# A planned graph-and-attention kernel on eight cores: ones rows by GpSimd, orders planned anew

### What is the reference?

```python
def gnn(n, adj, w, bias):                       # n = layernorm(x)
    nbr = adj @ n
    edge = jnp.einsum('ij,ji->i', adj, adj)[:, None]
    return jnp.concatenate((n, nbr, edge), axis=1) @ w + bias
x = x + gnn(layernorm(x), adj, w, bias)
sx = jnp.einsum('bsh,ndh->bnsd', layernorm(x), hl_w) + hl_b[None, :, None, :]
q = jnp.einsum('bnsd,neod->bneso', sx, wq)
k = jnp.einsum('bnsd,nod->bnso', sx, wk)
v = jnp.einsum('bnsd,nod->bnso', sx, wv)
scores = jnp.einsum('bnesd,bntd->bnest', q, k) * d ** 0.5 + causal
qkv = jnp.einsum('bnest,bntd->bnesd', jax.nn.softmax(scores, -1), v)
# softmax gates over the experts, residual, layernorm, fc1, relu, fc2, layernorm, softmax gate over heads
x = x + out
```

### What does the change do?

Three things change. The four ones rows of `keys` are filled by four GpSimd memsets in place of one DMA from the tile `ones`. Every kind of task gets a rank of its own for each of the four groups, where before many shared one. And `schedule()` books the changes between whole and strip matmuls (0.19 us to strips, 0.13 us to whole) in place of a fixed 0.14 us for each `pv` and `sums`; ready tasks that begin within a short reach of the engine's free time are ranked by rank alone, and a change of kind adds to the rank.

```diff
@@ RANKS: 18 kinds of (first, more per group) and one CHAIN -> 84 kinds x 4 groups
-    "chunk": (-2.15, -0.0), "cmax": (2.25, 0), "scores": (1.08, 0.0), "exp": (-14.27, 0.0), "pv": (16.62, 2.29),
...
+    "scores": (27.38, 14.76, 17.1, -3.53), "exp": (-43.42, 2.05, -14.36, 2.2), "pv": (59.43, 12.59, -7.8, 53.15),
+    "add_pair": (-14.71, 45.24, 73.21, 46.35), "sums": (-39.83, 2.13, 12.16, -49.09),
...
+    "store": (32.75, 31.32, -24.5, -6.24), "turn_over": (32.93, -27.58, 32.23, -48.25),
 }
+REACH = {"PE": 0.13, "ACT": 0.11, "DVE": 0.02, "POOL": 0.0}
...
@@ tasks()
-    add(("key_ones",), "SP", 0.0, [("rest_w",)], rank=0.6)
+    for h in range(NH):
+        add(("key_ones", h), "POOL", 1.9, [("key_ones", h - 1)] if h else [], shared=True)
...
-        add(("pv", t), "PE", (4 * n, 0.14), after, claim="O" if k == 0 else None, rank=3.5 + g)
+        add(("pv", t), "PE", (4 * n, 0.02), after, claim="O" if k == 0 else None)
...
-            add(("sums", p), "PE", (4 * n, 0.14), after, rank=3.4 + g)
+            add(("sums", p), "PE", (4 * n, 0.02), after)
...
@@ schedule()
+STRIPED, TO_STRIPS, TO_WHOLE = ("pv", "sums", "col_sum"), 0.19, 0.13
...
-            if best is None or (start, rank) < best[0]:
-                best = (start, rank), name, bank
+            turn = 0.0
+            if on == "PE" and (name[0] in STRIPED) != striped:
+                turn, rank = TO_WHOLE if striped else TO_STRIPS, rank + RANKS["turn_over"][0]
+            key = (max(start, clock[on] + REACH.get(on, 0.0)), rank, start)
+            if best is None or key < best[0]:
+                best = key, name, bank, max(start, clock[on] + turn)
...
@@ build(), SyncE
-                elif kind == "key_ones":
-                    sp.wait_ge(const_steps, 6)
-                    sp.dma_start(keys[KR:KR + 4, :, :].bitcast(F32).rearrange("r h (b c) -> r (h b) c", c=P),
-                                 ones[KR:KR + 4, :].unsqueeze(1).to_broadcast([4, NH * NT, P])).then_inc(key_ones_in, 16)
@@ build(), GpSimd
-                if kind == "bias":
+                if kind == "key_ones":
+                    h = name[1]
+                    pool.memset(keys[KR:KR + 4, h, :].bitcast(F32), 1.0).then_inc(s["key_ones"], 1)
+                    pool.wait_ge(s["key_ones"], h + 1)
+                elif kind == "bias":
@@ build(), TensorE, before each scores
-                    pe.wait_ge(key_ones_in, 16)
+                    pe.wait_ge(s["key_ones"], NH)
```

More of the change, by code:

```diff
@@ new lines @@
+    "edge_sum": (66.84, -0.62, 33.48, -27.04), "nbr": (-11.26, -41.22, 22.23, 25.73),
+    "base": (29.44, -14.39, -21.71, 25.8), "edge_w": (11.8, 7.27, 9.07, 12.52),
[4 rows of a table added]
+    "sxT": (-42.65, -27.29, -23.63, -28.77), "keys": (21.72, 35.79, -2.52, 13.35),
+    "queries": (7.76, -4.71, 21.01, 29.35), "hi_k": (38.92, 20.64, 13.82, 23.82), "lo_k": (2.76, -13.89, 67.57, 25.31),
+    "hi_q": (-5.68, -0.25, -36.58, -7.3), "lo_q": (1.08, 43.47, 17.25, -20.89),
+    "values": (-24.78, 31.09, -39.51, -22.7), "v": (-44.95, 15.34, -37.35, -46.73),
@@ new lines @@
+    "fc2": (-29.93, 19.87, -0.56, 9.41), "fc_out": (-32.26, 27.5, -38.47, -21.85), "back": (20.74, 1.3, 22.72, 4.39),
[3 rows of a table added]
+    "foutT": (-22.06, 7.16, 1.85, 29.03), "fout": (12.2, -55.26, 46.25, -55.57),
+    "out_logits": (76.01, 0.5, -25.56, 40.97), "out_shift": (19.47, -21.24, -43.27, -44.06),
+    "out_exp": (-10.7, -7.11, 15.76, -12.9), "result": (-15.49, 74.45, -27.31, -61.99),
+    "store": (32.75, 31.32, -24.5, -6.24), "turn_over": (32.93, -27.58, 32.23, -48.25),
+}
+REACH = {"PE": 0.13, "ACT": 0.11, "DVE": 0.02, "POOL": 0.0}
@@ L94, in query_group, with group_of @@
+TAIL = ("own_back", "logits", "mix_turn", "gate_shift", "gate_exp", "shared", "centred1", "square1", "var1", "rstd1", "normed1", "fx_turn", "fxT", "nonzero", "fc1", "hidden", "hidden_m", "fc2", "fc_out", "back", "centred2", "square2", "var2", "rstd2", "normed2", "out_turn", "foutT", "fout", "out_logits", "out_shift", "out_exp", "result", "store")
+def group_of(name):
     kind, i = name[0], name[1] if len(name) > 1 else 0
@@ L98, in query_group, with rank_of @@
         return UNITS[i][0]
[L99 to L108, removed]
+    if kind in ("add_pair", "sums"):
+        return TILES[2 * i][0]
+    if kind == "pv":
+        return TILES[i][0]
+    if kind in TAIL:
+        return HG * i + HG - 1
+    return i % NG
+def rank_of(name):
+    kind = name[0] + "_x1" if name[0] in ("rstd", "refine") and name[1] >= NG else name[0]
+    return RANKS[kind][group_of(name)]
 MB = 3.15
+LOADED = ("x", "gnn_w", "rest_w", "block", "strip")
 def tasks():
@@ L118, in add @@
     def add(name, on, us, after=(), claim=None, free=None, rank=1, shared=False):
-        todo[name] = (on, us, list(after), claim, free, shared, rank_of(name, rank))
+        todo[name] = (on, us, list(after), claim, free, shared, rank if name[0] in LOADED else rank_of(name))
     for i in range(WARM):
-        add(("warm", i), "PE", (GW, 0.0), [("warm", i - 1)] if i else [], rank=9)
+        add(("warm", i), "PE", (GW, 0.0), [("warm", i - 1)] if i else [])
     for g in range(NG):
@@ L146, in tasks @@
         before = lambda kind: [(kind, g - 1)] if g else []
[L147 to L152, removed]
@@ L153, in tasks @@
-        add(("turn", g), "PE", (2 * GW, 0.05), [("xn", g), ("xn_b", g)] + before("turn"), claim="ANY", rank=2)
+        add(("stats1", g), "DVE", 1.3, [("x", g)] + before("stats1"))
+        add(("rstd", g), "ACT", 0.56, [("stats1", g)] + before("rstd"))
+        add(("refine", g), "DVE", 0.78, [("rstd", g)], shared=True)
+        add(("xn", g), "DVE", 0.64, [("refine", g)] + before("xn"), shared=True)
+        add(("xn_b", g), "ACT", 0.9, [("refine", g)] + before("xn_b"))
+        add(("bias", g), "POOL", 1.3, [("xn", g), ("xn_b", g), ("gnn_w",)] + before("bias"), shared=True)
@@ L154, in tasks @@
+        add(("turn", g), "PE", (2 * GW, 0.05), [("xn", g), ("xn_b", g)] + before("turn"), claim="ANY")
         add(("xnT", g), "ACT", 0.62, [("turn", g)] + before("base"), free=("turn", g))
-        add(("zero", g), "PE", (GW, 0.05), before("cols"), claim="E", rank=0)
-        add(("cols", g), "ACT", 0.62, [("col_sum", g, q) for q in range(g, NG)] + before("edge_w"), free=("zero", g), rank=0)
+        add(("zero", g), "PE", (GW, 0.05), before("cols"), claim="E")
+        add(("cols", g), "ACT", 0.62, [("col_sum", g, q) for q in range(g, NG)] + before("edge_w"), free=("zero", g))
@@ L158, in tasks @@
         add(("edge_sum", g), "DVE", 1.55, [("edge", og, j) for og, j in EDGES if og <= g and j // GT == g] + [("bias", g)],
             rank=0, shared=True)
[L160 to L168, removed]
@@ L169, in tasks @@
-        add(("norm", g), "PE", (2 * GW, 0.05), [("xn2", g), ("xn2_b", g)], claim="ANY", rank=0)
-        add(("xn2T", g), "ACT", 0.62, [("norm", g)] + before("features"), free=("norm", g), rank=0)
-        add(("features", g), "PE", (4 * GW, 0.05), [("xn2T", g), ("rest_w",)], claim="ANY", rank=0)
+        add(("nbr", g), "ACT", 0.62, [("acc", g, BLOCKS - 1)] + before("group"), free=("acc", g, 0))
+        add(("base", g), "PE", (4 * GW, 0.05), [("xnT", g), ("gnn_w",)] + before("base"), claim="M0")
@@ new lines, in tasks @@
+        add(("edge_w", g), "PE", (4 * GW, 0.05), [("cols", g), ("base", g)])
+        add(("group", g), "PE", (4 * GW, 0.05), [("nbr", g), ("base", g)])
+        add(("x1", g), "DVE", 2.04, [("group", g), ("edge_sum", g), ("edge_w", g)], free=("base", g))
+        add(("rstd", NG + g), "ACT", 0.56, [("x1", g), ("rstd", NG + g - 1)])
+        add(("refine", NG + g), "DVE", 0.78, [("rstd", NG + g)], shared=True)
+        add(("xn2", g), "DVE", 0.64, [("refine", NG + g)] + ([("norm", g - 2)] if g > 1 else []), shared=True)
@@ L172, in tasks @@
+        add(("xn2_b", g), "ACT", 0.9, [("refine", NG + g)] + ([("norm", g - 2)] if g > 1 else []))
+        add(("norm", g), "PE", (2 * GW, 0.05), [("xn2", g), ("xn2_b", g)], claim="ANY")
+        add(("xn2T", g), "ACT", 0.62, [("norm", g)] + before("features"), free=("norm", g))
+        add(("features", g), "PE", (4 * GW, 0.05), [("xn2T", g), ("rest_w",)], claim="ANY")
         add(("sxT", g), "ACT", 1.0, [("features", g)] + before("keys") + before("values") + before("queries"),
-            free=("features", g), rank=0)
@@ L174, in tasks @@
-        add(("keys", g), "PE", (4 * GW, 0.05), [("sxT", g)], claim="ANY", rank=0)
-        add(("queries", g), "PE", (2 * GW, 0.45), [("sxT", g)], claim="ANY", rank=0)
+            free=("features", g))
+        add(("keys", g), "PE", (4 * GW, 0.05), [("sxT", g)], claim="ANY")
+        add(("queries", g), "PE", (2 * GW, 0.45), [("sxT", g)], claim="ANY")
         for n in range(NH):
[L177 to L180, removed]
@@ L181, in tasks @@
-        add(("values", g), "PE", (4 * GW, 0.05), [("sxT", g)], claim="ANY", rank=0.2)
-        add(("v", g), "ACT", 0.62, [("values", g)], free=("values", g), rank=0.2)
```

(59 more changed lines are left out.)

41 lines of the change are left out of this document (24 added, 17 removed), and 10 rows, old and new, of the table RANKS.

### Where does the old version spend its time?

One profiled execution on the slowest core, in us unless ns is written; L12 is line 12 of the kernel. 1 busy time (PEld: TensorE's weight loads), 2 busy tenths in 40 slices (PEclk: granted clock), 3 DMA queues, 4 the chain that ended last, 5 costly groups with the idle time before them and its releaser, 6 DMA issues.

```text
span 243.9 us, 4003 instructions; the slowest of 8 cores (240.5 to 243.9 us)
## 1 busy us (share of the span) xinstructions
PE 219.4 (90%) x1345; PEld 118.7 (49%) x1345; DVE 157.4 (65%) x436; ACT 105.3 (43%) x232; POOL 46.2 (19%) x36
## 2 busy tenths in 40 slices
PE   6679999849999969999999799999999949999882
PEld 2244426314366435576547466556665525456330
DVE  2558763742789359683977979888856661574734
ACT  2313201311934492354923479654523815750121
POOL 2042200000000000000000433454423253761000
PEclk9858999997999997999999999999986967999998
DMA  6999999999999959600000000000000000000000
GB/s 176 258 304 319 331 326 265 273 210 288 340 262 327 314 142 248 226 24 3 0 1 0 19 0 3 1 3 0 0 3 0 3 0 1 3 3 13 0 0 11
DMA packets 12552, 28.66 MB, mean 117 GB/s; under 512 B 1396, under 2 KB 4084, under 8 KB 12532
## 3 DMA queue, kind: packets, MB, share of 16 engines
q1 hardware_dynamic: 12532, 28.40, 39.3%
HBM read 28.01 MB, written 0.26 MB: 116 GB/s over the span
## 4 chain that ended last, share of the span: by engine, by line
PE 58%; DMA 23%; DVE 11%; ACT 3%; issue 3%; SPq 2%; POOLq 0%; DVEq 0%; ACTq 0%
DMA strips<-adj_rows 19%; PE bank_A L1012 14%; PE bank_O L1125 7%; DMA pack<-weights 4%; PE bank_O L1134 4%; PE bank_S L1091 3%; PE bank_S L1112 3%; PE bank_E L1112 2%; PE bank_A L1112 2%; PE bank_A L1091 2%; PE bank_E L1026 2%; DVE newton L629 1%; PE bank_M L998 1%; DVE newton L628 1%; PE bank_M L1112 1%
## 5 line engine op out<-in xcount | busy, mean ns | idle before, releaser
L1012 PE MATMUL bank_A<-blocks,xn 128*128 128x512 f32 x128 | 65.2, 639 | 4.0 <-DMA blocks<-adj_turned 4.0
L607 POOL TENSOR_TENSOR probs<-probs 128x1024 f32<-128x1024 f32 (+2 forms) x20 | 38.5, 1930 | 150.6 <-PE bank_O L1125 132.5
L659 DVE CUSTOM_DVE_ANT_0 strips<-strips,blocks 128x512 f32<-128x512 f32 (+3 forms) x40 | 24.7, 636 | 21.9 <-DMA strips<-adj_rows 18.6
L1012 PEld LDWEIGHTS bank_A<-blocks,xn 128*128 128x128 f32 x128 | 24.1, 202 | 27.8 <-issue 19.5
L708 DVE TENSOR_REDUCE chunk_max<-bank_S 128x1 f32<-128x512 f32 (+1 forms) x35 | 21.6, 624 | 8.7 <-PE bank_S L1091 8.5
L1125 PE MATMUL bank_O<-probs,v_all 128*32 128x256 f32 (+3 forms) x320 | 24.6, 379 | 0.5 <-ACT row_sums L920 0.5
L933 ACT ACTIVATE probs<-bank_S 128x512 f32<-128x512 f32 (+3 forms) x28 | 14.7, 530 | 13.1 <-PE bank_S L1112 10.0
L902 ACT ACTIVATE keys<-bank_S 32x512 fp32r<-32x512 f32 x24 | 14.1, 588 | 12.2 <-PE bank_S L1063 11.9
L1091 PE MATMUL bank_S<-keys,queries 96*128 96x512 f32 (+1 forms) x35 | 16.6, 474 | 0.0
L933 ACT ACTIVATE probs<-bank_E 128x512 f32<-128x512 f32 (+3 forms) x19 | 9.6, 506 | 16.1 <-PE bank_E L1112 16.0
L933 ACT ACTIVATE probs<-bank_A 128x512 f32<-128x512 f32 (+3 forms) x23 | 12.4, 541 | 6.4 <-PE bank_A L1112 4.0
(11 more groups left out here) (223 smaller groups left out, 363.7 us busy)
## 6 DMA issues: line engine op xcount, KB each, us to landing
blocks<-adj_turned SPq DMA_DIRECT2D x32, 512.0 KB, 13.4
strips<-adj_rows SPq DMA_DIRECT2D x28, 256.0 KB, 13.9
x<-x_tokens SPq DMA_DIRECT2D x4, 256.0 KB, 8.4
strips<-adj_rows SPq DMA_DIRECT2D x4, 192.0 KB, 14.1
pack<-weights SPq DMA_DIRECT2D x1, 653.5 KB, 17.3
strips<-adj_rows SPq DMA_DIRECT2D x4, 128.0 KB, 14.4
pack<-weights SPq DMA_DIRECT2D x1, 320.0 KB, 10.0
strips<-adj_rows SPq DMA_DIRECT2D x4, 64.0 KB, 14.1
```

Of the source, the lines that this page charges most:

```text
L607: pool.tensor_tensor(total, total, more, ALU.add).then_inc(s["add_pair"], 1)
L659: dve.tensor_tensor_reduce(out=strip, in0=strip, in1=blocks[:, n % BLOCK_RING, j % BLOCK_TILES, cols], scale=1.0, scalar=0.0, op0=ALU.mult ...
L1012: last = pe.matmul(bank[:], xn[:, first + j, :], blocks[:, n % BLOCK_RING, j, :], start=i == 0 and j == 0, stop=i == BLOCKS - 1 and j == B ...
```

### How fast was the old version?

| what | before |
|---|---|
| time, median of 3 runs | 244.96 us (244.94 to 248.7) |
| the profiled execution | 245.74 us |
| its span, slowest core (fastest) | 243.9 us (240.5) |
| TensorE busy | 219.4 us (90%) |
| VectorE, ScalarE, GpSimd busy | 157.4, 105.3, 46.2 us |
| mean granted TensorE clock, core 6 | 0.933 |
| HBM read | 28.01 MB |

### What did the forecast say?

The prediction took TensorE to bound the kernel from about 100 us, when transfers are nearly done, to about 220 us. Its sum was 245.0 - 4.5 - 1.4 + 1.5, or 240.6 us, 8 times in 10 between 235.0 and 246.0 us.

### Faster or slower?

The edit saved 4.7% of the run time.

| | before | after |
|---|---|---|
| time, median of 4 runs each | 245.11 us | 233.52 us (233.2 to 233.97) |
| ratio, 95% interval | 1 | 0.9531 (0.9509 to 0.9552) |
| span of the profiled execution, slowest core (fastest) | 243.9 us (240.5) | 231.7 us (228.9) |
| TensorE busy | 219.4 us | 207.8 us |
| mean granted clock by core | 0.933 to 0.972 | 0.979 to 0.989 |

The account below looks back on a forecast made before the run.

Parts of the forecast that it names:

- the wait and the lower clock: First half's tail, better ordered among the last group's scores, may take 1 to 2 us off the 3.09 us wait and lower clock.
- The ones rows: Filling these rows of `keys` lies off TensorE's path either way, and the dropped transfer was small; no gain counted.
- the four early memsets: On GpSimd, which has nothing to do before the biases, so they are free.
- The joined strips: In pv and sums, a quarter of 60 batches join a neighbour, at about 0.3 us a run: 15 x 0.3 is 4.5 us.
- The 1.5 us taken back: Allowance for held batches making exp and GpSimd pair sums wait, and for the new order in the transfer-bound first 100 us.
- The slower way that the prediction named: One more late block or held probability tile idles TensorE 3 us twice, halved clock behind: 251 us; slower by over 2%, chance 0.12.
- The last tail: The last half's serial tail of some 24 us, beginning at about 220 us, does not shorten.

### Why was the prediction wrong?

The prediction was 240.6 us, with 235.0 to 246.0 us as its range and more chance for within 2% than for faster. The time was 233.5 us. Three things in the kernel before held it up: a wait of TensorE behind the first half's tail with a lower clock after it, a small transfer in the way of the adjacency blocks, and strip matmuls that stood alone. With these three mended in the kernel before and nothing else, it took 234.3 us against 245.2 us. The prediction put the second at nothing and the first far too low; its price for the third was right.

1. **TensorE stood in its queue behind the first half's tail: the largest part for the typical core.** Two operations of VectorE on 128 x 4 numbers took 2.32 and 2.26 us in place of 0.17 us while GpSimd ran its pair sums. TensorE waited 3.09 us for their result with attention work ready behind it, and ran 3.4 to 6.8 us at half clock after that. With one pair sum held back until the tail had its rows, the two took 0.17 and 0.16 us, the wait was gone, the median span of a core fell by 5.4 us and the kernel's time by 3.4 us. The prediction saw the wait and the lower clock, and gave 1 to 2 us for them, 1.4 us in its sum, as though most of both would stay. This term was mis-sized, by a factor of two and a half in the time and of four on the typical core. The timeline had 3.09 us of wait, and behind it pairs of score matmuls at 0.80 us in place of 0.50 us. That two tiny operations of 2.3 us stood behind the wait was in the chain of waits and wasn't used. In the new kernel most of the tail's VectorE operations carry the mark `shared=True`, which keeps the scheduler from planning them beside GpSimd's, and more attention work stands before the turn; a VectorE operation is still held for 1.53 us there, and TensorE doesn't wait for it. That the marks are what moved the turn is argued, not shown.

2. **The ones rows were not off the path.** The prediction said that they lie off it either way and called the dropped transfer small. It also said that transfers bound the first 100 us, and this one stood in the same queue. Its 128 KB went as 256 packets of 512 bytes to four partitions. Around it the throughput fell from 330 to 184 and 160 GB/s for 8 us, and TensorE waited 3.54 us for an adjacency block. With only that transfer replaced by memsets the kernel before took 242.4 us against 245.2 us; with only the transfer put back the changed kernel lost 2.6 us, and the issue of the next block took 9.0 us in place of 1.0 us. This step failed outright. That the four early memsets are free held: they were done at 9.6 us, and GpSimd's first other work started at 16.2 us.

3. **The joined strips were right in price and number, and the end-to-end size came close in part by luck.** A run of strip matmuls costs about 0.3 us beyond its work, said the prediction, and a quarter of the batches, 15, would join: 4.5 us. The changed kernel has 17 runs fewer by its timeline. With ten batches joined alone, four runs fewer in a stretch with the same work, idle time and clock took 1.1 us off it, 0.28 us each. End to end these ten gave 3.3 us, but that also holds 4.2 us less at half clock on the average core and 1.4 us of new waits for exp. The Trainium skill says in "TensorEngine Tiling (Array Packing)", section "Key Properties", that changing the tiling mode drains TensorE. The trace agrees in that each change costs time, 0.31 us for there and back from start to start.

4. **The 1.5 us taken back did not show.** The prediction feared late blocks and starved exp from the new order. The last `acc` matmul started at 127.2 us on average, against 129.8 us before, but that is the dropped transfer: with the ones rows written by GpSimd and the old order it started at 126.5 us, and with the transfer and the new order at 129.5 us. So the new order itself started it 0.7 us later without the transfer and 0.3 us sooner with it. TensorE waited for ScalarE's probabilities 0.5 us in all, 0.6 us before. The slower way that the prediction named, 251 us, was two waits of 3 us added to 245 us, with nothing for the lower clock behind them; no such wait came.

5. **The last tail does not shorten, and didn't:** 22.1 us from its first matmul to the end, in both kernels; the prediction put it at some 24 us.

The three parts, each alone, gave 3.4, 2.7 and 3.3 us by the time, 9.4 us in all, and their intervals overlap, so the time doesn't rank them. By the median span of a core they gave 5.4, 3.9 and 2.45 us, 11.75 us in all; together they gave 10.25 us by this measure. So they share some 1.5 us, which fits that the joined strips alone also removed halved stretches, but no run separates it.

### What carries over to other kernels?

Don't price a small transfer by its bytes alone: at the 330 GB/s around it, 128 KB would be 0.4 us, an estimate, and the transfer cost 2.6 to 2.7 us. Look at its packets, its shape and what is issued behind it. Constants that an idle engine can write before it has work were worth taking off the queue. Where VectorE and GpSimd work at once, look for tiny VectorE operations that last as long as a GpSimd instruction, and see which in-order queue stands behind them: hold the GpSimd work back, or queue other work before the wait. Removing a halved stretch brought nothing measurable where TensorE ran into a wait some 15 us later.

### What was not expected of the hardware?

- TensorE's clock fell while the engine was busy without a gap. In before core 6 shows 12.00 us busy of 12.00 from 178 us on, at a mean clock of 0.72, behind sixteen matmuls of 16 and 4 columns in 1.9 us. Eight fillers of 256 columns among them kept it at 1.00 on all eight cores. But with ten sums batches moved and no fillers, the same sixteen matmuls were followed by a halved stretch on two cores only, and in the changed kernel on one: these matmuls alone don't bring the clock down. What else it takes stays open.
- VectorE operations on 128 x 4 numbers, with two inputs in SBUF, took 2.32 and 2.26 us while GpSimd added probability tiles, and 0.17 us otherwise.
- A copy from SBUF to SBUF of 128 KB held the loads from HBM back. Its packets themselves took 77 ns on average, in the trace with 5.88 us of wait behind them. Packets of 4096 bytes took 357 ns in the same stretch (33.7 to 42.0 us), and 200 ns there in the changed kernel without the copy. The issue of the next load took 7.0 to 9.3 us on seven of eight cores, where it took 0.3 to 1.0 us without the copy. The Trainium skill says in "DMA: Bandwidth & Descriptors", section "Rules for kernel authors", that an outermost dimension smaller than 16 confines a DMA to at most as many engines; here it is four. If so, 64 packets of 77 ns are 5 us of each of four engines, an estimate of that page's rule with this trace's duration. The rows here don't tell which engines took the packets, so where inside the DMA engines the time went stays open. The share of DMA was 1.04 to 1.05 from 32 to 44 us, so by this measure all sixteen were busy.
